# A third place for the second alignment's minima and stays

## The edit

`MINIMA = [2, 3]` gives the second alignment three places for `col_min` and `stays`; the first keeps two. The third lies over the first context buffer (`ctxT0`), so `align(1)` first waits for the last distance products and squares, and clears the one border column of the new `stays`. The minima of group q now wait for `code_gap` of group q-3, and `code_final(q)` is issued in the second step of group q+3, not q+2; three are left for after the last step, not two.

```diff
+MINIMA = [2, 3]
...
+def minima_slot(g, q):
+
+    return q % MINIMA[g]
...
+        contexts_at = cursor[0]
+        col_min.append(place("col_min2", [CB, L]))
+        stays.append(place("stays2", [CB, LW], BF16))
+        assert cursor[0] <= align_end
+        at(contexts_at)
         ctxT = [place(f"ctxT{i}", [2, KC, HC]) for i in range(2)] + more_ctxT
...
             def code_stays(g, q):
 
-                tb, k0, n, i = table[g], q * CB, code_width(q), q % 2
-                if q >= 2:
-                    e.wait_ge(coded, g * CODES + q - 1)
+                tb, k0, n, i, places_ = table[g], q * CB, code_width(q), minima_slot(g, q), MINIMA[g]
+                if q >= places_:
+                    e.wait_ge(coded, g * CODES + q - places_ + 1)
...
             def align(g):
-                tb = table[g]
+                tb, places_ = table[g], MINIMA[g]
+                if g:
+
+                    e.wait_ge(product, UNITS)
+                    e.wait_ge(squared, UNITS)
+                    e.memset(stays[2][:, :, L:LW], 0.0).then_inc(third_clear, 1)
+                    e.wait_ge(third_clear, 1)
...
-                    low = col_min[q % 2][:, at, :]
+                    low = col_min[minima_slot(g, q)][:, at, :]
...
-                    if at == 0 and q >= 2:
-                        e.wait_ge(gapped, half_count(g, q - 2, 1))
+                    if at == 0 and q >= places_:
+                        e.wait_ge(gapped, half_count(g, q - places_, 1))
                     e.tensor_tensor(low, prev[:, 1:W], prev[:, 0:L], ALU.min).then_inc(step_done, 1)
                     if at == 0 and q >= 1:
                         code_stays(g, q - 1)
-                    if at == 1 and q >= 2:
-                        code_final(g, q - 2)
+                    if at == 1 and q >= places_:
+                        code_final(g, q - places_)
...
-                for q in range(CODES - 2, CODES):
+                for q in range(CODES - places_, CODES):
                     code_final(g, q)
...
             def code_gap(g, q, h):
 
 
-                i, steps = q % 2, half_steps(q, h)
+                i, steps = minima_slot(g, q), half_steps(q, h)
```

More of the change, by code:

```diff
@@ L487, in build @@
         dist_out = [sem(f"dist_out{i}") for i in range(DISTS)]
-        filled, padded, table_in = sem("filled"), sem("padded"), sem("table_in")
+        filled, padded, table_in, third_clear = sem("filled"), sem("padded"), sem("table_in"), sem("third_clear")
         step_done, stayed, gapped, barred, edged, coded, back_done, termed, spread = (
@@ L780, in code_final @@
             def code_final(g, q):
-                k0, n, i = q * CB, code_width(q), q % 2
+                k0, n, i = q * CB, code_width(q), minima_slot(g, q)
                 e.wait_ge(barred, half_count(g, q, 1))
```

## What the kernel has to compute

```python
def _dtw_cost(D):
    row0 = jnp.cumsum(D[0])
    def row_step(prev_row, d_row):
        first = d_row[0] + prev_row[0]
        def col_step(left, inp):
            d_ij, up, diag = inp
            r = d_ij + jnp.minimum(jnp.minimum(up, left), diag)
            return (r, r)
        _, rest = lax.scan(col_step, first, (d_row[1:], prev_row[1:], prev_row[:-1]))
...
def _backtrack(R, T1, T2):
    def step(carry, _):
...
        choice = jnp.argmin(jnp.stack([cd, cu, cl]))
```

## The kernel as it stood

| quantity | before |
|---|---|
| time, median of 3 runs | 1186.69 us |
| profiled execution: time, span | 1189.48 us, 1188.2 us |
| TensorE busy | 1010.7 us (85%) |
| VectorE busy | 663.2 us (56%) |
| ScalarE busy | 489.3 us (41%) |
| mean granted TensorE clock | 0.939 |

### One profiled run, no edit

One profiled execution on the slowest core, in us unless ns is written; L12 is line 12 of the kernel. 1 busy time (PEld: TensorE's weight loads), 2 busy tenths in 40 slices (PEclk: granted clock), 3 DMA queues, 4 the chain that ended last, 5 costly groups with the idle time before them and its releaser, 6 DMA issues.

```text
span 1188.2 us, 15519 instructions
## 1 busy us (share of the span) xinstructions
PE 1010.7 (85%) x4892; PEld 597.8 (50%) x4892; DVE 663.2 (56%) x2316; ACT 489.3 (41%) x839; POOL 115.9 (10%) x150
## 2 busy tenths in 40 slices
PE   5886639888981899988897599888999999999998
PEld 2332213333330455544665365646676767676776
DVE  4994859999999667587569613436411111111116
ACT  4884726666770445323331154232222222222221
POOL 1000000000000000000000000000243434252210
PEclk9998979999996899989898799788899999999999
DMA  9999954565777889240050097394122222123015
GB/s 353 323 304 272 267 154 144 159 192 155 229 217 204 275 276 341 89 160 0 1 184 1 0 340 239 99 354 167 48 73 62 77 65 78 60 78 110 31 48 183
DMA packets 123806, 190.47 MB, mean 160 GB/s; under 512 B 9008, under 2 KB 93136, under 8 KB 123728
## 3 DMA queue, kind: packets, MB, share of 16 engines
q1 hardware_dynamic: 117840, 171.13, 46.4%
q0 software_dynamic: 5888, 18.36, 5.1%
HBM read 165.43 MB, written 24.03 MB: 159 GB/s over the span
## 4 chain that ended last, share of the span: by engine, by line
PE 56%; DVE 30%; DMA 5%; issue 4%; ACT 3%; SPq 2%; POOL 0%; DVEq 0%; ACTq 0%; POOLq 0%
PE bank L1791 13%; PE bank L1638 8%; PE bank L1822 7%; PE bank L1659 4%; DVE table L807 4%; PE bank L1783 4%; DMA spaced<-dist 3%; DVE beyond L823 3%; DVE passed L828 3%; PE bank L1802 3%; PE bank L1814 2%; DVE col_min L800 2%; PE bank L1565 2%; DVE z L744 2%; DVE stays L777 2%
## 5 line engine op out<-in xcount | busy, mean ns | idle before, releaser
L1009 DVE TENSOR_TENSOR hid<-bank,act_s 128x352 f32<-128x352 f32 x104 | 54.2, 523 | 230.5 <-PE bank L1791 178.8
L1791 PE MATMUL bank<-w_up,srcT 128*128 x512 | 162.9, 460 | 0.7 <-ACT srcT L1411 0.7
L1549 PE MATMUL bank<-sq,ones 128*64 128x402 f32 (+1 forms) x512 | 101.0, 515 | 37.9 <-ACT sq L1274 37.8
L1419 ACT ACTIVATE act_s<-bank 128x352 f32<-128x352 f32 x104 | 48.0, 464 | 202.0 <-PE bank L1791 120.7
L1791 PEld LDWEIGHTS bank<-w_up,srcT 128*128 128x128 f32 x512 | 96.0, 189 | 47.9 <-issue 4.1
L1565 PE MATMUL bank<-table,ident 128*128 128x402 f32 x144 | 67.9, 555 | 57.7 <-DVE stays L777 48.5
L1543 PE MATMUL bank<-ctxT,latT 128*64 128x402 f32 (+1 forms) x512 | 102.1, 520 | 5.4 <-DMA ctxT<-ctx_tr_dram 4.7
L1274 ACT ACTIVATE sq<-ctxT 128x1608 f32<-128x1608 f32 x64 | 97.5, 1526 | 10.4 <-DMA ctxT<-ctx_tr_dram 10.4
L1638 PE MATMUL bank<-rows_c,on_path 128*64 128x256 f32 (+1 forms) x832 | 100.7, 394 | 0.8 <-ACT on_path L1336 0.5
L1822 PE MATMUL bank<-w_dn,hidT 128*128 (+1 forms) x384 | 93.6, 380 | 0.4 <-DVE y_sb L1023 0.4
L1311 ACT ACTIVATE code<-bank,unpassed 128x402 bf16<-128x402 f32 x72 | 42.2, 590 | 120.5 <-PE bank L1567 120.5
(11 more groups left out here) (291 smaller groups left out, 1630.3 us busy)
## 6 DMA issues: line engine op xcount, KB each, us to landing
rows_c<-ctx_nat_dram SPq DMA_DIRECT2D x32, 896.0 KB
ctxT<-ctx_tr_dram SPq DMA_DIRECT2D x32, 804.0 KB, 8.3
ctxT<-ctx_tr_dram SPq DMA_DIRECT2D x32, 797.0 KB, 7.9
rows_c<-ctx_nat_dram SPq DMA_DIRECT2D x32, 640.0 KB
spaced<-dist SPq DMA_DIRECT2D x128, 101.0 KB, 4.0
w_up<-w_t_dram SPq DMA_DIRECT2D x16, 704.0 KB, 13.0
table<-spaced SPq DMA_DIRECT2D x48, 202.0 KB, 4.5
w_dn<-w_t_dram SPq DMA_DIRECT2D x16, 256.0 KB, 5.4
```

The lines of the kernel that those rows point to most:

```text
L1009: e.tensor_tensor(hid[i][:, :], psum[2 * i + 1][:, 0:HH], act_s[i][:, :], ALU.mult).then_inc(hid_done, 1)
L1549: last = e.matmul(ps[b * T:(b + 1) * T, 0:nq], ones[:, 0:T], sq[i][:, b, k, 0:nq], start=False, stop=(k == KC - 1))
L1791: last = e.matmul(psum[2 * i + m][:, 0:HH], srcT[t % 2][:, k, :], w_up[:, bass.ds(ex, 1), m, k, columns], start=(k == 0), stop=(k == KC - 1))
```

## On the chip

Change in run time: -0.43%.

With the change the kernel took 1181.82 us (median of five runs, 1180.76 to 1185.74); the kernel before took 1187.51 us beside it. The ratio is 0.9957, with a 95% interval of 0.9937 to 0.9977: about 5.1 us faster, by 2.7 to 7.5 us. The profiled execution took 1185.74 us (span 1184.5 us), the slowest of the five; it came to the second alignment 2.3 us later than that of before did, by the start of the last multiplication of the path features ahead of it (380.88 against 378.57 us). So the two traces are compared stage by stage, not by their absolute times.

The account below looks back on a forecast made before the run. The prediction took TensorE as the bound for most of the second alignment, VectorE between 520 and 540 us. Gains of 3.30 us less 0.37 us gave about 2.9 us, so 1186.7 became 1183.8 us, range 1180.5 to 1187.5.

Parts of the forecast that it names:

- its 3.30 us: Second alignment: the summed gain from two VectorE waits, 1.69 us at 510.43 and 1.61 us at 528.65.
- most of VectorE's waits for TensorE only parked it behind a busy TensorE: Second alignment: of 25.2 us in nine VectorE waits at the minima, most were held to bring no gain when removed.
- the wait of 8.69 us at 406.41 us: VectorE's wait at a group's first minima, named as merely parked behind busy TensorE, so counted as no gain.
- 1.69 us at 510.43 and 1.61 us at 528.65: VectorE waits in the second alignment, counted as gained in full because TensorE runs dry after each; 3.30 us.
- The second term: VectorE's wait of 1.61 us at 528.65, counted in full; TensorE runs dry for 4.30 us at 537.61 afterwards.
- VectorE's lead can't be banked: Second alignment: VectorE's later row additions and recurrence steps need results that TensorE gives at its own pace.
- The costs: Memset at the second alignment's head, bounded by 0.37 us, and one more code subtraction after the last step, free.
- The way to a slower end, a lower clock: VectorE's changed timing idles TensorE elsewhere, one more 20 us slice at low clock: about 1188 us; over 1% slower, chance 0.02.
- both late terms: The gains counted from VectorE's waits at 510.43 us (1.69 us) and 528.65 us (1.61 us).
- the 4 us feared: Possible loss if TensorE's clock is low (0.79) for one more 20 us slice: a fifth of it.

## Afterwards

### Why the prediction was right, and which steps were not

The prediction was 1183.8 us, 2.9 us faster; measured were 1181.82 us, and 5.1 us faster (2.7 to 7.5). It held, but two of its steps did not, and their errors were of opposite sign, so that the time came out near is partly luck: from its 3.30 us, 0.76 us were left in the first pair of traces, and 2.76 us came from where it counted nothing.

**The main cause.** At a group's boundary VectorE had its new minima, which must wait until TensorE has read the old ones, queued ahead of the stays, which TensorE needs next. So TensorE waited for an instruction that stood behind a wait for TensorE. With two places this cost TensorE 2.76 us at three boundaries (near 407, 422 and 447 us): the stretch from its second block of row sums to the key weights' products took 47.2 us in all three traces of kernels that keep that order, and 44.45 us in all five of kernels that break it. The third place breaks it by taking the wait away. Merely issuing the stays ahead of the waiting minima, with two places, was 5.6 us faster (ratio 0.9953, 0.9935 to 0.9971), as good as the whole change; the third place for stays and the later codes, without the minima's, gave 1.0001 (0.9987 to 1.0015).

**That most of VectorE's waits for TensorE only parked it behind a busy TensorE: wrong for three of them.** The prediction named the wait of 8.69 us at 406.41 us as one of that kind. It is true of its length, but not of its end: the stays followed it, and TensorE, at 407.79, followed them. The prediction put these three boundaries at nothing. The timeline puts TensorE's gaps of 1.42 us there down to ScalarE. That was the wait which the view names, not the one that ended last: at 422.44 us ScalarE had been done for 0.78 us and the stays for 0.10 us. At this boundary the chain of waits of before gave a hint, a piece of "issue", a time in which it found nothing that was waited for:

```profile
421.06 0.61 ACT code L1311
421.67 0.77 issue
422.44 0.91 PE bank L1565 x2
```

The Trainium skill, in "Perfetto Trace Analysis", section "Identifying Dependency Chains", says that the text of an instruction shows the semaphores that it waits on, and that one which waits for several engines may have more waits in instructions put ahead of it. The gap at 422.44 us agrees: `code_gap` waits for `barred`, `stayed` and `step_done`, and the view names one.

**1.69 us at 510.43 and 1.61 us at 528.65, 3.30 us in sum: the right mechanism, too large a size.** The prediction took these two waits of VectorE as gained in full, since TensorE ran dry after each. Both waits are gone. Of the first, TensorE gained its own idle time before the transposes of the first chunk, 1.96 us in the trace before and 0.58 us after (1.38 us):

```profile
517.55 1.09 PE L1746 MATMUL bank<-ident,hn 128*128 128x128 f32 x8 [0.58 <-DVE hn L716]
```

Of the second it gained 0.41 us, in the stretch up to the next chunk's transposes, 24.36 us before and 23.95 after. Together that is 1.79 us of 3.30. The second term shrank on the way. Counted from the first chunk's transposes, VectorE's stays, at 536.52 us before and 535.10 after, came only 0.64 us earlier, because VectorE had two new waits: 0.42 us for TensorE's gate products, which took 2.93 us, not 2.52, at a lower clock, and 0.54 us ahead of its statistics, for which the view finds no cause. TensorE's own gap of 1.42 us at 530.02, behind the second wait, went as well, but TensorE then only idled longer for the next stays, 4.95 us and not 4.30, and worked on them at half clock:

```profile
522.36 0.19 DVE L986 COPY lg<-bank 128x32 f32<-128x32 f32 x1 [0.42 <-PE bank L1752]
...
530.45 0.43 DVE L690 BATCH_NORM_STATS2 stats<-xr 128x6 f32<-128x256 f32 x1 [0.54 <-issue]
...
536.20 1.68 PE L1582 MATMUL bank<-table,ident 128*128 128x402 f32 x2 [4.95 <-DVE stays L788]
537.67 1.55 PE L1583 MATMUL bank<-col_min,less 128*128 128x402 f32 x2
```

The same two products took 0.91 and 1.48 us before. More was given back ahead of all this: 0.55 us where TensorE, now early, waited for context rows,

```profile
461.32 1.05 PE L1655 MATMUL bank<-rows_c,on_path 128*64 128x256 f32 x7 [0.48 <-DMA rows_c<-ctx_nat_dram]
```

and 0.48 us where the last sums of the values and the output projection ran with 0.76 of the clock, not 1.00. So from the key weights to the second chunk's transposes the trace after is only 0.76 us shorter (93.18 against 93.94 us), and a second trace after was 96.25 us there. In that stretch executions of one kernel differ by more than the effect.

**That VectorE's lead can't be banked: right.** Its waits moved from the minima (25.2 us in nine times) to the row additions (15.5 us in five).

**The costs: right, and smaller than allowed.** The border's memset took 0.06 us, and the first minima started 1.29 us after the last path features' multiplication, not 1.14; that is 0.15 us, where 0.37 was set down. One more code subtraction at the end did no harm:

```profile
382.07 0.06 DVE L804 MEMSET stays<- 128x4 bf16 x1
...
555.34 0.57 DVE L796 TENSOR_TENSOR code<-stays,code 128x808 bf16<-128x808 bf16 x1
...
564.59 0.69 DVE L953 TENSOR_TENSOR kv<-bank,val 128x512 f32<-128x512 f32 x1 [1.76 <-PE bank L1676]
```

VectorE still waits 1.76 us for TensorE afterwards, as it did before (1.77).

**The way to a slower end, a lower clock: not shown as an effect of the change.** In the first pair of traces the granted clock fell from 0.79 to 0.67 between 520 and 540 us and from 1.00 to 0.92 between 500 and 520, and it took part of both late terms, not the 4 us feared. But the second trace of the kernel before had 0.93 between 500 and 520 us, and the second trace after had 0.86 between 520 and 540, so the clock there differs by as much between executions of one kernel.

**What stays open.** The traced sum in the alignment is 2.76 + 0.76 = 3.5 us. The interval of the change, 5.1 us (2.7 to 7.5), holds it. But with the third place for the minima alone the kernel was 6.7 us faster (5.1 to 8.1), which 3.5 us do not reach, so part of the gain is probably not located. A candidate is the last 378 us: they were 378.6 us long, with a low clock near 815 us, in three of the four traces whose late groups keep the stays behind the waiting minima, and 376.0 to 376.8 us in the fourth and in all four whose late groups do not. Whether freeing the late groups makes that low clock rarer, or this is chance, is not settled. Nor is what the late groups bring on average: from the `ones,val` sums to the second chunk's transposes the two quietest traces are 1.2 to 1.3 us shorter (44.09 and 44.16 us against 45.40), and others less or not at all. With the early groups alone the kernel was 2.5 us faster, with all of them (stays first, two places) 5.6 us, and the intervals overlap.

### What to carry to other kernels

Where an engine works in order, look at what stands behind each wait for a free buffer: if the consumer that frees it needs one of the instructions behind, the two engines turn in a cycle, and changing two instructions' order can bring as much as another buffer, as it did here. A long wait of an engine that has time to spare is judged by what follows it, not by its length. When a view names one releaser for an instruction that waits for several things, set the ends of all of them beside its start: the one that ended about 0.1 us before it was the real one here. A piece of unexplained "issue" in the chain can mark such a place, as the 0.77 us did at 421.67 us.

### What the runs showed of the hardware

TensorE's clock made stages of one and the same program differ by up to 3.1 us, more than half of the whole change. Two traces of the kernel before show it at two places.

At the head of the second alignment, from the last path features to TensorE's second block of row sums, they took 22.97 and 19.86 us. In both, TensorE had idled for over 25 us ahead of its first sums there and began them at half clock (1.2 GHz). In the first trace the granted clock was 0.67 from 385 to 395 us and 0.66 from 395 to 400; in the second it was 0.80 and then 1.00. Of the difference, 28 row sums with the same instructions make 1.7 us, 4.93 us long against 3.24 us.

From the last layer norm of the fourth chunk to the end they took 378.58 and 376.73 us. In the 8 us that begin 4 us after the chunk's transposes the granted clock was 0.58 in the first and 1.00 in the second, though in the 4 us ahead of it TensorE had been busy for 3.06 us in both, at a clock of 0.98 and 1.00.

The Trainium skill, in "TensorE: Matmul & The Clock Gate", section "What's actually happening", says that the clock is released by activity, and that the phase in which the kernel meets the watch on it varies, so that the same kernel starts with different numbers of slow matmuls from run to run. These pairs of traces agree that one program is slowed by different amounts, and show it in mid kernel.

Stages in which the clock is full throughout, like the 44 to 47 us from the second block of row sums to the key weights' products (granted clock 1.00), repeat to 0.02 us with the same order of instructions. Effects of 2 to 3 us can be told apart in single traces there, but not in the whole time.
